# The second layer norm's mean from the row sums of the last additions, and half of the shared down projection moved behind the last but one expert's

**Profile.** One profiled execution on the slowest core, in us unless ns is written; L12 is line 12 of the kernel. 1 busy time (PEld: TensorE's weight loads), 2 busy tenths in 40 slices (PEclk: granted clock), 3 DMA queues, 4 the chain that ended last, 5 costly groups with the idle time before them and its releaser, 6 DMA issues.

```text
span 238.3 us, 3540 instructions; the slowest of 8 cores (233.8 to 238.3 us)
## 1 busy us (share of the span) xinstructions
PE 226.9 (95%) x1026; PEld 169.3 (71%) x1026; DVE 177.1 (74%) x305; ACT 145.9 (61%) x419; POOL 148.9 (62%) x154
## 2 busy tenths in 40 slices
PE   6399989999999999999999989999999999999994
PEld 4277876888686858876688856777777777678663
DVE  1469899946959896897898999969994496483422
ACT  3356874686765778757766764584559657444440
POOL 1047979736976758635976878698767998420000
PEclk9779999999999999999999999999999999999999
DMA  5999721530050000003999999917999760000001
GB/s 126 197 309 218 256 47 41 182 88 3 1 176 0 0 3 0 0 0 102 267 245 197 224 177 168 214 67 104 139 155 223 174 113 3 0 3 0 0 1 47
DMA packets 6915, 25.42 MB, mean 107 GB/s; under 512 B 1392, under 2 KB 2032, under 8 KB 4976
## 3 DMA queue, kind: packets, MB, share of 16 engines
q1 hardware_dynamic: 5744, 16.54, 24.4%
q0 software_dynamic: 1152, 8.65, 22.4%
HBM read 33.58 MB, written 0.26 MB: 142 GB/s over the span
## 4 chain that ended last, share of the span: by engine, by line
PE 71%; POOL 8%; DVE 7%; DMA 4%; issue 4%; ACT 3%; SPq 2%; DVEq 0%; ACTq 0%; POOLq 0%
PE banks L496 7%; PE banks L500 7%; PE banks L503 6%; PE banks L487 6%; POOL work L1140 4%; PE banks L760 4%; DMA kv_plain<-in_wv 4%; PE banks L657 4%; PE banks L626 4%; PE banks L563 3%; PE banks L587 3%; PE banks L585 3%; PE banks L586 3%; PE banks L623 3%; PE banks L534 3%
## 5 line engine op out<-in xcount | busy, mean ns | idle before, releaser
L1140 POOL TENSOR_TENSOR work<-work_plain,work 128x512 fp32r<-128x512 f32 x48 | 61.5, 1292 | 21.4 <-ACT work L964 15.4
L961 ACT ACTIVATE work_plain<-banks 128x512 f32<-128x512 f32 x48 | 28.9, 601 | 29.8 <-DVE banks L1361 26.0
L1288 DVE TENSOR_REDUCE mx<-banks 128x1 f32<-128x512 f32 (+1 forms) x48 | 31.7, 682 | 6.8 <-PE banks L563 6.7
L964 ACT ACTIVATE work<-banks 128x512 fp32r<-128x512 f32 x48 | 28.9, 602 | 0.0
L1071 POOL TENSOR_TENSOR work_plain<-work_plain 128x512 f32<-128x512 f32 x16 | 23.6, 1478 | 7.5 <-issue 5.2
L1354 DVE TENSOR_TENSOR banks<-banks,work_plain 128x512 f32<-128x512 f32 x39 | 26.9, 689 | 0.8 <-ACT work_plain L961 0.3
L496 PE MATMUL banks<-work 128*128 128x512 f32 x92 | 26.8, 408 | 0.0
L500 PE MATMUL banks<-work 128*128 128x512 f32 x92 | 25.5, 391 | 0.3 <-DVE work L1220 0.3
L503 PE MATMUL banks<-work 128*128 128x512 f32 x92 | 25.2, 390 | 0.0
L1062 POOL TENSOR_TENSOR rr<-sse,mhalf 128x4 f32<-128x4 f32 x16 | 18.4, 1149 | 10.6 <-ACT sse L882 10.6
L879 ACT ACTIVATE work_plain<-banks 128x128 f32<-128x128 f32 x64 | 17.0, 292 | 11.8 <-PE banks L487 7.1
(11 more groups left out here) (161 smaller groups left out, 497.4 us busy)
## 6 DMA issues: line engine op xcount, KB each, us to landing
kv<-in_wexp POOLq DMA_DIRECT2D x5, 1088.0 KB, 17.4
work_plain<-in_wq SPq DMA_DIRECT2D x4, 1024.0 KB, 8.1
work_plain<-in_wo SPq DMA_DIRECT2D x4, 1024.0 KB, 10.1
q_plain<-in_ctxt SPq DMA_DIRECT2D x8, 256.0 KB, 3.6
work_plain<-in_sw SPq DMA_DIRECT2D x1, 1536.0 KB, 20.2
work<-in_wexp POOLq DMA_DIRECT2D x1, 1088.0 KB, 24.6
kv_plain<-in_wk SPq DMA_DIRECT2D x4, 256.0 KB, 6.8
kv_plain<-in_wv SPq DMA_DIRECT2D x4, 256.0 KB, 9.2
```

The lines of the kernel that those rows point to most:

```text
L961: act.activation(p[:, s % RING], ps_s[s % RING], ACT.Exp, scale=SCALE).then_inc(p_done, 1)
L964: act.activation(ph[:, s % RING], ps_s[s % RING], ACT.Exp, scale=SCALE).then_inc(ph_done, 1)
L1140: pool.tensor_tensor(pl[:, s % RING], p[:, s % RING], ph[:, s % RING].bitcast(F32), ALU.subtract)\
L1288: dve.tensor_reduce(mx[:, g % 2, heads[0]:heads[1], c:c + 1].rearrange("p h a -> p (h a)"), ps_m[max_bank(j)][:, 0:count * n].rearrange("p ...
```

**Old kernel.**

| | us |
|---|---|
| time, median of 3 runs (lowest to highest) | 240.81 (240.56 to 240.89) |
| the profiled execution: its own time | 240.07 |
| its span on the slowest core, core 2 | 238.3 |
| spans of all cores | 233.8 to 238.3 |
| PE busy | 226.9 (95% of the span) |
| DVE / ACT / POOL busy | 177.1 / 145.9 / 148.9 |
| granted clock of PE from 208 to 236 us | 1.00 |
| ACT, squares of 128x128 with a row sum (L879): one activation | 0.292 |
| the read of its accumulator that follows each | 0.223 |
| ACT table loads (L919, L949, L995, L1006): one | 1.283 |
| POOL, variance plus eps (L1029), then its power (L1031) | 0.38, 0.57 |
| ACT: first copy after the transpositions (L836) starts at | 211.48 |
| ACT: the gate's sigmoid (L1005) starts at | 213.07 |

**Computes.**

```python
def _layernorm(x, axis=-1, eps=1e-05):
    m = jnp.mean(x, axis=axis, keepdims=True)
    v = jnp.var(x, axis=axis, keepdims=True)
    return (x - m) / jnp.sqrt(v + eps)

def _L0_ffn_ref(x, gate_w, w1, w2, w3, sw1, sw2, sw3, expert_bias):
    ...
    scores = jax.nn.sigmoid((xt @ gate_w.T).astype(jnp.float32))
    _, sel = jax.lax.top_k(scores + expert_bias[None, :], TOP_K)      # 2 of 8 experts, hidden size 352
    ...
    routed_out = _grouped_swiglu(routed_in, w1, w2, w3, num_tokens_per_expert)      # bfloat16
    shared = jax.nn.silu(xt @ sw1.T) * (xt @ sw3.T) @ sw2.T           # float32
    out = shared.at[tok_idx].add(routed_out)

x = x + _L0_xattn_ref(_layernorm(x, axis=-1), ctx_2048, ...)
x = x + _L0_ffn_ref(_layernorm(x, axis=-1), ...)
```

**Change tried.** The sums of the rows come out of the last head's two additions (`accum_out`), one operation adds them and divides by D, and the mean is subtracted as before. The variance is no longer taken on VectorE: ScalarE squares (mean - x) with a row sum and GpSimd makes 1/std from it. There are 8 filler matmuls ahead of the transpositions instead of 11. The order at the end of TensorE's work becomes: shared down projection half 0, down projection of expert 6, transposition of expert 7, shared half 1, down projection of expert 7.

```diff
-KEEP_WARM = 11
+KEEP_WARM = 8
...
-                def shared_down():
+                def shared_down(j):
                     pe.wait_ge(hs_low_done, 1)
-                    for half, ps in zip(HALVES, ps_last):
-                        for f in range(NF):
...
+                    half, ps = HALVES[j], ps_last[j]
+                    for f in range(NF):
...
-                shared_down()
+                shared_down(0)
+                expert_down(E - 2)
                 turn_expert(E - 1)
-                expert_down(E - 2)
+                shared_down(1)
                 expert_down(E - 1)
...
                 act.activation(warm[:, :], ones[:, 0:1], ACT.Sigmoid)
+                act.wait_ge(x_mean, 1)
+                act.activation(xsq, xres[:, :], ACT.Square, scale=-1.0, bias=xmean[:, 0:1], accum_out=xspread[:, 0:1])\
+                    .then_inc(x_squared, 1)
...
-                rsqrt(XB)
+                pool.wait_ge(x_squared, 1)
+                pool.tensor_scalar(vare[:, XB:XB + 1], xspread[:, :], 1.0 / D, LN_EPS, ALU.mult, ALU.add).then_inc(vare_done, 1)
+                pool.wait_ge(vare_done, XB + 1)
+                pool.tensor_tensor(rstd[:, XB:XB + 1], vare[:, XB:XB + 1], mhalf[:, 0:1], ALU.pow).then_inc(rstd_done, 1)
...
-                for n, (h, cols, ps) in enumerate(LAST_OUT):
+                def last_head(n, accum_out=None):
...
-                                             scalar=inv[:, (KVH - 1) % 2, h:h + 1], in1=xres[:, cols], op0=ALU.mult, op1=ALU.add)\
-                        .then_inc(x_added, 1)
-                for j, cols in enumerate(HALVES):
-                    dve.wait_ge(x_added, REP * KVH + j)
-                    dve.bn_stats(stats[:, XB + j, :], xres[:, cols]).then_inc(stat_done, 1)
-                dve.wait_ge(stat_done, XB + len(HALVES))
-                dve.bn_aggr(mv[:, XB, :], stats[:, XB:XB + len(HALVES), :].rearrange("p a k -> p (a k)"))\
-                    .then_inc(mv_done, 1)
+                                             scalar=inv[:, (KVH - 1) % 2, h:h + 1], in1=xres[:, cols], op0=ALU.mult, op1=ALU.add,
+                                             accum_out=accum_out).then_inc(x_added, 1)
+
+                for n in range(REP - 1):
+                    last_head(n)
+                for j in range(len(HALVES)):
+                    last_head(REP - 1 + j, xsum[:, j:j + 1])
+                dve.wait_ge(x_added, REP * KVH + 1)
+                dve.tensor_scalar(xmean[:, :], xsum[:, 0:1], xsum[:, 1:2], 1.0 / D, ALU.add, ALU.mult).then_inc(x_mean, 1)
+                dve.wait_ge(x_mean, 1)
                 for cols in HALVES:
-                    dve.wait_ge(mv_done, XB + 1)
-                    dve.tensor_scalar(xc[:, cols], xres[:, cols], mv[:, XB, 0:1], None, ALU.subtract).then_inc(xn_done, 1)
+                    dve.tensor_scalar(xc[:, cols], xres[:, cols], xmean[:, 0:1], None, ALU.subtract).then_inc(xn_done, 1)
```

More of the change, by code:

```diff
@@ L174, in build @@
         invf = sb("invf", [P, HALF])
-        stats = sb("stats", [P, XB + len(HALVES), 6])
-        mv = sb("mv", [P, XB + 1, 2])
+        stats = sb("stats", [P, XB, 6])
+        mv = sb("mv", [P, XB, 2])
+        xsum = sb("xsum", [P, len(HALVES)])
+        xmean = sb("xmean", [P, 1])
+        xspread = sb("xspread", [P, 1])
         vare = sb("vare", [P, XB + 1])
@@ L296, in build @@
         sil = part(at, 2 * FP).rearrange("p (j k) -> p j k", j=2)
+        xsq = part(at, D)
         at += 2 * FP
@@ L356, in build @@
         o_copied, out_mm = sem("o_copied"), sem("out_mm")
+        x_mean, x_squared = sem("x_mean"), sem("x_squared")
         x_added, xt_turned, xt_copied, gated, scored = (
@@ L783, in turn_hidden @@
                     mm.then_inc(hs_turned, 1)
-                def shared_down():
+                def shared_down(j):
                     pe.wait_ge(hs_low_done, 1)
-                    for half, ps in zip(HALVES, ps_last):
-                        for f in range(NF):
[L789 to L792, removed]
+                    half, ps = HALVES[j], ps_last[j]
+                    for f in range(NF):
+                        cols = slice(f * P, (f + 1) * P)
+                        pe.matmul(ps[:, 0:D // 2], hs_split[:, 0, cols], sw2_high[f][:, half], start=(f == 0), stop=False)
+                        pe.matmul(ps[:, 0:D // 2], hs_split[:, 0, cols], sw2_low[:, f, half], start=False, stop=False)
+                        pe.matmul(ps[:, 0:D // 2], hs_split[:, 1, cols], sw2_high[f][:, half], start=False, stop=False)
                 def turn_expert(e):
@@ L1381, in _ @@
                 dve.wait_ge(inv_done, KVH)
-                for n, (h, cols, ps) in enumerate(LAST_OUT):
+                def last_head(n, accum_out=None):
+                    h, cols, ps = LAST_OUT[n]
                     dve.wait_ge(out_mm, REP * (KVH - 1) + n + 1)
```

**After the run.** The edit hardly moved the run time (-0.46%).

| | before | changed |
|---|---|---|
| time, median of 22 runs each | 240.87 us | 239.69 us |
| ratio, undisturbed runs (95% interval) | | 0.9954 (0.9940 to 0.9968) |
| the profiled execution: its own time | 240.07 | 240.82 |
| longest span in it | 238.3 (core 2) | 237.6 (core 0) |
| time above the longest span | 1.77 | 3.22 |

The kernel is 1.1 us faster (1 - 0.9954, times 240.87), between 0.8 and 1.4. A run is called undisturbed where the cores of neither die show the lower granted clock, with a longer time, that some executions of either kernel have. The last two rows of the table matter further down.

A forecast was written before the change was run, and what follows sets the result against it. The prediction took the chain to run through VectorE beside TensorE at the norm and the tail. Gains of 0.6 us and 0.35 us sum to 0.95 us, from 240.81 to about 239.9 us, range 239.3 to 240.6.

The forecast's parts named there:

- The mean comes 0.6 us earlier: Norm on VectorE: one small operation replaces 0.93 us of statistics and aggregate; the subtraction starts near 209.95, 0.6 us earlier.
- Eight fillers end with it, so that the transpositions start 0.6 to 0.7 us earlier: TensorE at the norm: eight fillers of 0.23 us end near 210.54, where transpositions start instead of at 211.22.
- Squares and 1/std stay off the chain: ScalarE at the norm: squares take 0.55 us, ending before the first copy; 1/std is ready near 211.8, ahead of the sigmoid.
- What is won is kept: From 1/std and the gate to the tail: TensorE is the chain without a gap, so the norm's 0.6 us stay.
- The tail gains 0.35 to 0.4 us: Tail: the last addition starts as TensorE ends, near 235.15, gaining 0.4 us; 0.35 after the queue of two stores.
- Both reasons named: Tail: about 0.13 us waiting for expert 7's transposed rows is covered; VectorE's 512-column addition runs over 1 us earlier.
- The strongest way to the other side: ScalarE: squares missing from the sigmoid's table, two loads of 1.28 us, up to 2 us late, 242.0 us; slower 0.07.

**Why the prediction was right, and what it didn't see.**

Predicted were 239.9 us, a gain of 0.95 us; the medians were 240.87 before and 239.69 after, ratio 0.9954 (0.9940 to 0.9968), a gain of 1.1 us (0.8 to 1.4). The main cause is that VectorE subtracts the mean 0.63 us earlier and three filler matmuls fewer stand ahead of TensorE's transpositions, so that these start 0.69 us earlier; the new order of the tail adds 0.29 us. Both are read as distances along the chain of waits, which agree to 0.05 us over all 8 cores: from the first of the last ten output projections to the last two additions 30.00 us before and 29.08 after, 0.92 us less.

That the time agrees so well with this sum is in part luck. In the changed kernel the device time lies 2.31 us above the longest span on average, in the kernel before 1.79, so 0.5 us of what the cores gain is lost behind their spans. With a time 1.1 us shorter the longest spans must then be about 1.6 us shorter, an estimate from these means, and the distances explain 0.92 of them. Where the other 0.7 us come from stays open: they would have to lie ahead of the last output projections, whose start differs by up to 4.5 us between the cores of one execution, or be chance.

- **The mean comes 0.6 us earlier: right.** Measured from the first of the last ten output projections the subtraction began at 4.70 us and not at 5.33. The two reads of a row sum cost 0.08 us each and the mean 0.21, where two statistics and an aggregate had stood.
- **Eight fillers end with it, so that the transpositions start 0.6 to 0.7 us earlier: right, 0.69.** They started at 5.28 us after the same point and not at 5.97, and neither half does it alone. With the whole change but 11 fillers they started at 5.98, as before; with 8 fillers and the old statistics at 5.75, with 0.46 us of idle TensorE, and by the end of the gate this gain was lost again (2.03 us from the transpositions to there, against 1.82). In the changed kernel VectorE is still the last to be ready, by 0.26 us.
- **Squares and 1/std stay off the chain: right.** There was no table load for the squares. They took 0.72 us where 0.55 had been reckoned, and ended 0.06 us ahead of the first copy, closer than was forecast. From the transpositions to the gate's end the chain took 1.86 us and not 1.82, but the squares aren't to blame: the four transpositions take 0.53 us there and not 0.46, the fillers and the gate behind them as long as before to 0.01. They now start when the first half of the centred rows is there (210.57) and the second half follows at 210.77. With 8 fillers and no squares they took longer still, 0.70 us.
- **"What is won is kept", as TensorE has no gap down to the tail: right but for 0.06 us, as compute.** From the transpositions to the shared down projection it was 20.33 us against 20.27, most of it the wait among the transpositions.
- **The tail gains 0.35 to 0.4 us: mechanism right, size too large; 0.29.** The prediction had the last addition start when TensorE ends, and that 0.1 us earlier than before. It starts 0.12 us behind TensorE's end (234.87 against 234.75), since the first half's own result lets VectorE start only at 234.53 and the second half follows 0.34 behind. Both reasons named count, the larger one for less than was thought. With the copy of expert 7's rows covered but the 512-column addition held back the distance from the first shared matmul to the last additions was 3.80 us, against 3.76 before and 3.47 in the change, so nothing is won while that addition ends the chain. TensorE's matmuls ended 0.06 us earlier with the cover, not 0.13, and this counts once the addition is away; the other 0.23 us are the addition's.
- **The strongest way to the other side was the wrong one.** No table load came. What could have undone the gain wasn't among the rivals: where TensorE's last 16 KB packet of instructions arrives. The new norm with the old tail took 1.0015 (0.9997 to 1.0032) of the kernel before, though its compute was 0.65 us shorter: on half of the cores of its trace that packet fell among the two final stores, which then landed 2.0 to 3.6 us after their issue and not 1.7 to 2.0. Three fillers removed and nothing else made the kernel 1.0041 of before (1.0017 to 1.0064), with the packet in the same place on four cores. With three more warm-up matmuls at the very start of the program, so that the packet comes ahead of the stores again, the norm alone took 0.9974 (0.9954 to 0.9994). Over 80 cores in 10 traces the span ended 4.15 to 4.85 us after the last additions' start on the 8 cores with the packet in that place, and 2.98 to 3.25 on all others.

The step that was missing in the prediction is this one: that a change in the number or order of TensorE's instructions is itself a change. In the kernel as changed, the packet is not among the stores on any of the 16 cores of its two traces, so the gain at the two places isn't taken back there. That is a matter of where the new tail put it, not of the design, and the prediction was lucky in it. It isn't free either: in six of 21 runs the device time lies 2.8 to 3.4 us above the longest span where the kernel before has 1.74 to 1.84, and in the profiled one a packet arrives on the slowest core 2.2 us after the span's end. That the packet makes this extra time isn't shown; the runs of the changed kernel with three more warm-up matmuls, meant to settle it, left only 3 undisturbed ones, and none that decides.

**What to carry to other kernels.**

Compare traces by distances between two pieces of the chain and not by starts or by total times: they showed 0.05 us where the times show 0.4. Filler matmuls and the work that they bridge belong together: shortening one without the other gained nothing by the end of the gate. And where a change removes, adds or moves instructions of an engine with a long unrolled program, look where its last instruction packets fall against the final stores, and test by padding the idle start, with the same padding on the kernel before beside it; a gain that vanishes can be this and nothing in the change.

**What the runs showed of the hardware.**

- A 16 KB packet on the instruction queue q8 between issue and landing of two 128 KB stores goes with a landing time of 2.0 to 3.6 us in place of 1.7 to 2.0, and on two of the eight such cores with a second issue on SyncE of 1.78 and 2.25 us in place of 0.43. The two kernels with it on four cores of their trace were each about 1 us of 240 slower than their compute.
- Cores with the same program and the same instruction count place that packet differently: with the norm alone 0.9 to 1.0 us after the additions' start on cores 0 to 3 and 2.4 to 2.6 us ahead of it on cores 4 to 7, in one execution.
- The row sum of a VectorE addition costs a separate read of 0.08 us, the one of a ScalarE activation 0.19 us.
